# Spreading the source digits by TensorE and making their one-hots on ScalarE, in the score stage of a graph kernel's last pass

## What was changed

The low digits of a unit are loaded as one row on one partition (2 KB). TensorE spreads them: two matmuls with a row of ones as weights and 512 digits as moving data fill two PSUM banks (of turn or pick, by turns), one unit ahead. ScalarE makes the one-hot in two steps, 1 where the distance is 0 and 0 elsewhere: the absolute distance to the partition number, read from PSUM into the new tile ldist, then Relu(1 - distance) into lonet. VectorE's comparison for lonet goes away, that for onet stays, and so do the mask and the sums.

```diff
--- before.py
+++ after.py
@@ -2394,20 +2394,24 @@
 
     width = 2 * PARTS
     with Mem(nc) as m, stage(nc, "hot", "low_hot", "matched", "low_matched", "scored", "masked", "picked", "low_scored", "high_made",
-                             "red_turned", "red_kept", "chosen", "s_kept", *(f"{n}{v}" for n in ("row", "low") for v in range(3))) as (
+                             "red_turned", "red_kept", "chosen", "s_kept", "low_spread", "low_apart", "ones_set",
+                             *(f"{n}{v}" for n in ("row", "low") for v in range(3))) as (
             block, hot, low_hot, matched, low_matched, scored, masked, picked, low_scored, high_made,
-            red_turned, red_kept, chosen, s_kept, *loads):
+            red_turned, red_kept, chosen, s_kept, low_spread, low_apart, ones_set, *loads):
         row, low = loads[0:3], loads[3:6]
         brow = hold(0, 3, BT * P)
         onet = hold(3 * BT * P, 2, BT * P)
         lrow = hold(5 * BT * P, 3, LB * BLK)
         lonet = hold(5 * BT * P + 3 * LB * BLK, 2, LB * BLK)
+        ldist = hold(5 * BT * P + 5 * LB * BLK, 1, LB * BLK)
+        lones = m.sb("q_lones", [1, P], BF16)
         highi = m.sb("q_highi", [P, K2, NB], I32)
         high = m.sb("q_high", [P, K2, NB])
         mask = m.sb("q_mask", [P, 2, K2, LB, NT])
         dst = m.sb("q_dst", [P, K2, G, 2])
         red = m.sb("q_red", [HALF, 2, 2, BLK])
         hit, own_hit, turn, pick = (banks[:, n:n + 2, :] for n in range(0, 8, 2))
+        wide_low = (turn, pick)
         hits = hit[:, :, 0:BT * width].rearrange("p v (k g w) -> p v k g w", k=K2, g=U)
         own_hits = own_hit[:, :, 0:LB * K2 * NT].rearrange("p v (k b w) -> p v k b w", k=K2, b=LB)
 
@@ -2417,8 +2421,8 @@
             blocks = low_row.rearrange("(b g) e -> b (g e)", g=LB)
             for v in range(units):
                 if v >= 3:
-                    sp.wait_ge(low_hot, v - 2)
-                sp.dma_start(lrow[:, v % 3, :], blocks[v:v + 1].broadcast_to([P, LB * BLK])).then_inc(low[v % 3], 16)
+                    sp.wait_ge(low_spread, v - 2)
+                sp.dma_start(lrow[0:1, v % 3, :], blocks[v:v + 1]).then_inc(low[v % 3], 16)
                 if v < UNITS:
                     if v >= 3:
                         sp.wait_ge(hot, v - 2)
@@ -2426,7 +2430,20 @@
 
         @block.tensor
         def _(pe):
+            def spread(v):
+                if v >= 2:
+                    pe.wait_ge(low_apart, v - 1)
+                pe.wait_ge(low[v % 3], 16 * (v // 3 + 1))
+                for w in range(2):
+                    last = pe.matmul(wide_low[v % 2][:, w, :], lones[:], lrow[0:1, v % 3, w * 512:(w + 1) * 512], start=True, stop=True)
+                last.then_inc(low_spread, 1)
+
+            pe.wait_ge(ones_set, 1)
+            spread(0)
+            spread(1)
             for v in range(units):
+                if v and v + 1 < units:
+                    spread(v + 1)
                 pe.wait_ge(low_hot, v + 1)
                 if v >= 2:
                     pe.wait_ge(picked, v - 1)
@@ -2463,6 +2480,15 @@
 
         @block.scalar
         def _(act):
+            for v in range(units):
+                act.wait_ge(low_spread, v + 1)
+                if v:
+                    act.wait_ge(low_hot, v)
+                act.activation(ldist[:, 0, :], wide_low[v % 2].rearrange("p w f -> p (w f)"), ACT.Abs, bias=c.part[:, 0:1], scale=-1.0).then_inc(low_apart, 1)
+                if v >= 2:
+                    act.wait_ge(low_matched, v - 1)
+                act.wait_ge(low_apart, v + 1)
+                act.activation(lonet[:, v % 2, :], ldist[:, 0, :], ACT.Relu, bias=c.ones[:, 0:1], scale=-1.0).then_inc(low_hot, 1)
             for q in range(2):
                 act.wait_ge(red_turned, q + 1)
                 act.copy(red[:, q], turn[0:HALF, q, :].rearrange("p (h e) -> p h e", h=2)).then_inc(red_kept, 1)
@@ -2473,10 +2499,6 @@
         @block.vector
         def _(dve):
             def prepare(v):
-                if v >= 2:
-                    dve.wait_ge(low_matched, v - 1)
-                dve.wait_ge(low[v % 3], 16 * (v // 3 + 1))
-                dve.tensor_scalar(lonet[:, v % 2, :], lrow[:, v % 3, :], c.part[:, 0:1], None, ALU.is_equal).then_inc(low_hot, 1)
                 if v < UNITS:
                     if v >= 2:
                         dve.wait_ge(matched, v - 1)
@@ -2498,6 +2520,7 @@
                 dve.wait_ge(picked, v + 1)
                 dve.tensor_reduce(source[:, :, v * LB:(v + 1) * LB, :].squeeze(3), mask[:, v % 2], AX.X, ALU.add).then_inc(low_scored, 1)
 
+            dve.memset(lones[:], 1.0).then_inc(ones_set, 1)
             dve.tensor_scalar(highi[:], e.block_src[:], P.bit_length() - 1, None, ALU.arith_shift_right).then_inc(high_made, 1)
             dve.wait_ge(high_made, 1)
             dve.tensor_copy(high[:], highi[:]).then_inc(high_made, 1)
```

## The computation

```python
def _gat_conv(x, W, a_src, a_dst, b, src, dst, n):
    xw = x @ W
    e = leaky_relu((xw @ a_src)[src] + (xw @ a_dst)[dst], 0.2)   # this sum, for every edge
    m = segment_max(e, dst, num_segments=n)
    ex = exp(e - m[dst])
    s = segment_sum(ex, dst, num_segments=n)
    alpha = ex / (s[dst] + 1e-16)
    return segment_sum(alpha[:, None] * xw[src], dst, num_segments=n) + b
```

## Where the time went without the edit

| what | value |
|---|---|
| time, median of 3 runs | 3017.9 us (3016.88 to 3020.28) |
| profiled execution, its own time | 3016.96 us |
| span of that execution in the trace | 3015.1 us |
| busy over the span: PE, PEld, DVE, ACT, POOL | 78%, 58%, 46%, 36%, 45% |
| score stage: first and last lonet one-hot begin (L2479) | 2203.49 and 2313.55 us |
| the same for the unit that follows the 44th (no onet there) | 2308.05 us |
| end of the stage's last reduction (L2499) | 2315.70 us |
| ScalarE idle ahead of its first work in the stage | 120.24 us |

### Its profile

One profiled execution on the slowest core, in us unless ns is written; L12 is line 12 of the kernel. 1 busy time (PEld: TensorE's weight loads), 2 busy tenths in 40 slices (PEclk: granted clock), 3 DMA queues, 4 the chain that ended last, 5 costly groups with the idle time before them and its releaser, 6 DMA issues. The chain is left out here.

```text
span 3015.1 us, 43933 instructions
## 1 busy us (share of the span) xinstructions
PE 2354.3 (78%) x11888; PEld 1751.8 (58%) x11888; DVE 1391.4 (46%) x3386; ACT 1079.0 (36%) x2865; POOL 1368.0 (45%) x1389
## 2 busy tenths in 40 slices
PE   3899636767677998999994787876755788874996
PEld 3465324545455777888873454654545677653675
DVE  6655336666666220000006112333267666655677
ACT  2422224444441211333232454345400665542320
POOL 1122377777730060000006677777564677775300
PEclk8999868788778899999996899887955999997998
DMA  5256444444421024766654433335386344434101
GB/s 187 85 166 204 151 112 112 115 118 114 113 57 30 1 85 150 223 197 214 201 163 135 133 105 105 106 105 190 101 292 220 114 132 129 125 116 140 48 1 43
DMA packets 253055, 387.42 MB, mean 128 GB/s; under 512 B 67037, under 2 KB 180777, under 8 KB 252844
## 3 DMA queue, kind: packets, MB, share of 16 engines
q0 software_dynamic: 63360, 178.37, 20.4%
q1 hardware_dynamic: 142592, 155.24, 16.3%
q10 hardware_dynamic: 46892, 51.32, 5.1%
HBM read 315.47 MB, written 69.35 MB: 128 GB/s over the span
## 5 line engine op out<-in xcount | busy, mean ns | idle before, releaser
L1135 POOL DMA_INDIRECT store<-rows,e_bsrc x392 | 395.9, 1010 | 203.5 <-issue 103.6
L1399 POOL DMA_INDIRECT at_rows<-values,e_brow x392 | 390.1, 995 | 139.7 <-issue 93.5
L2603 POOL DMA_INDIRECT cm_rows<-rows,e_bsrc x392 | 374.0, 954 | 140.4 <-issue 97.5
L1475 PE MATMUL at_part<-at_msg,store 128*128 128x265 f32 x880 | 278.9, 463 | 84.1 <-DVE at_msg L1630 48.9
L2706 PE MATMUL cm_part<-cm_rows,cm_one 128*128 x880 | 256.2, 429 | 91.5 <-SPq L2610 70.1
L1160 PE MATMUL banks<-ag_msg,ag_one 128*128 128x258 f32 x880 | 230.1, 400 | 73.7 <-issue 39.3
L1475 PEld LDWEIGHTS at_part<-at_msg,store 128*128 128x128 f32 x880 | 184.4, 225 | 155.0 <-DVE at_msg L1630 77.8
L2706 PEld LDWEIGHTS cm_part<-cm_rows,cm_one 128*128 128x128 f32 x880 | 171.7, 209 | 159.3 <-issue 138.0
L2868 DVE TENSOR_TENSOR store<-store,cm_part 128x256 f32 x220 | 92.5, 420 | 363.9 <-PE cm_part L2706 333.5
L2186 POOL DMA_INDIRECT je_y<-expert_out,slots x50 | 48.9, 978 | 465.9 <-issue 463.7
L1160 PEld LDWEIGHTS banks<-ag_msg,ag_one 128*128 128x128 f32 x880 | 166.7, 197 | 122.8 <-issue 51.3
(11 more groups left out here) (637 smaller groups left out, 4087.4 us busy)
## 6 DMA issues: line engine op xcount, KB each, us to landing
x_w<-in_L_ffn_W1p SPq DMA_DIRECT2D x32, 1024.0 KB
x_w<-in_L_ffn_W2p SPq DMA_DIRECT2D x32, 1024.0 KB, 5.2
values<-p_hv ACTq DMA_DIRECT2D x25, 1088.0 KB, 4.8
p_brow<-local_row SPq DMA_DIRECT2D x44, 320.0 KB, 3.6
xn_acc<-local_row SPq DMA_DIRECT2D x44, 320.0 KB
xn_acc<-low_row SPq DMA_DIRECT2D x49, 256.0 KB
expert_in<-z_z POOLq DMA_DIRECT2D x7, 1024.0 KB
at_rows<-values,e_brow POOLq DMA_INDIRECT x392, 2.8
```

What stands on the lines that cost most here:

```text
L1135: pool.indirect_dma_start(rows[:, b % slots, k, :], None, table, bass.IndirectOffsetOnAxis(index[:, k, b:b + 1], 0)).then_inc(gathered[b % ...
L1399: pool.indirect_dma_start(rows[:, b % RING, k, :], None, table, bass.IndirectOffsetOnAxis(e.block_row[:, k, b:b + 1], 0)).then_inc(gathere ...
L1475: last = pe.matmul(part[:, n % deep, 0:wide], one[:, n // U % 2, k, n % U, :], msg[:, n % 4, k, :], start=(k == 0), stop=(k == K2 - 1))
L2603: pool.indirect_dma_start(rows[:, b % SLOTS, k, :], None, table, bass.IndirectOffsetOnAxis(e.block_src[:, k, b:b + 1], 0)).then_inc(gather ...
```

## Expected

With the clock rising for much of the stage, ScalarE's 2.3 us was to decide, at about 2.45 us a unit: 120 us plus 1 at the start, minus 112, given as 8 us slower, 3025 us, between 3009 and 3044.

## Timing with the edit

The kernel now needs 1.4% more time.

The change made the kernel slower: 3062.5 us median (3060.03 to 3063.9) against 3018.34 us (3016.88 to 3022.11) for the kernel before in the same measurements, a ratio of 1.0143 with a 95% interval from 1.013 to 1.0156. The prediction gave 3025 us and a range up to 3044 us.

What follows compares the result with a forecast made beforehand.

Steps and rivals of the forecast that it cites:

- TensorE's sequence: Score stage, case at half clock: the spread adds about 0.86 us to 2.33, giving 2.8 to 3.2 us a unit, 20 to 40 us slower.
- The step that failed: the clock: TensorE's clock in the stage was expected to rise for much of it, giving about 2.45 us a unit and 3025 us.
- The idle time in TensorE's sequence: TensorE's 0.79 us idle per unit between low and hit matmuls, some of which the spread may fill.
- ScalarE's pair: Two dependent activations on the single ldist, about 1.15 us each: ScalarE needs 2.3 us a unit, 113 us over 49 units.
- What the change was to free: Per unit, 256 of 576 KB off the DMA and 0.49 us off VectorE, which waits 22.8 us for the two spreads.
- The ends of the stage: The first unit starts 1 us later; the last five units lose 0.9 us each, 4 to 5 us in all.
- The case for faster: Activations into bf16 take 1.0 us and TensorE keeps up at full clock: saves some 11 us, 3007 us; chance of faster 0.15.

## Afterwards

### Why the prediction was wrong

The main cause: TensorE was already nearly the limit of the score stage, and the change laid the spread (two matmuls of 512 columns a unit) onto it, where nothing hid it. Low matmuls below are the 24 of a unit with the source one-hot, hit matmuls the 10 with the target one-hot. A unit took 2.39 us before and 3.17 us with the change, 34.6 us over 44 units, of the 44 us by which the median rose. With the spread alone put on TensorE, and VectorE comparing, the unit took the same 3.17 us and the kernel 3056.8 us; with ScalarE's one-hots alone, and the digits spread by DMA, 2.55 us and 3034.4 us.

- **TensorE's sequence: named rightly, and set aside.** The prediction put TensorE at 2.33 us a unit before, idle time included, and the spread at 0.86 us at half clock, and gave 2.8 to 3.2 us and 20 to 40 us slower for that case. Measured were 0.96 us for the spread, 0.1 us more, and 3.17 us a unit. That was the case that came, and the forecast took another for the likelier; the median rose by 44 us, above that case's own 40, as the later start and the last five units (1.7 and 4.8 us) came on top of the 34.6.

- **The step that failed: the clock.** It was argued that TensorE's clock would rise for much of the stage, since other stretches with TensorE as busy ran near full clock; from that came 2.45 us a unit and 3025 us (120 plus 1 minus 112 is 9 us, not the 8 of the sum; that is not what missed). The premise held: just ahead of the stage TensorE was 70% busy (3.50 of 5 us, first line below) at full clock. The conclusion did not. The clock stayed at 0.50, 1.2 GHz, in all windows from 2205 to 2350 us, with TensorE 79% busy in the one from 2230 to 2260. It did not rise either when the spread worked with 128 rows of the array in place of one, nor when another order of the same instructions brought TensorE to 95% (28.57 of 30 us). The windows of the kernel before around the stage, first its start and then its end, show where the clock fell and rose:

```profile
2190.00:2195.00 5.00, 3.50 (x16) 2.31 (x14) 0.00 (x0) 2.20 (x10) 0.00 (x0) 1.00 0.24 80
2195.00:2200.00 5.00, 0.16 (x1) 0.00 (x0) 2.81 (x15) 0.43 (x2) 0.00 (x0) 0.76 0.24 79
2200.00:2205.00 5.00, 0.81 (x24) 0.71 (x24) 1.23 (x3) 0.00 (x0) 3.83 (x4) 0.50 0.85 201
```

```profile
2316.00:2320.00 4.00, 4.00 (x12) 2.69 (x11) 0.00 (x0) 1.05 (x2) 0.00 (x0) 0.50 0.02 4
2320.00:2324.00 4.00, 2.59 (x13) 1.76 (x11) 1.13 (x3) 2.38 (x3) 0.00 (x0) 0.94 0.00 0
```

  It fell where TensorE was idle between two stages (0.16 us busy of 5), and rose only after the f32 matmuls behind the stage, with TensorE busy without a gap for 4 us. The Trainium skill, in "TensorE: Matmul & The Clock Gate", Part 1, says that the gate sets the clock by how busy TensorE has been recently; the fall agrees with it (0.16 of 5 us). The busy time in the profile did not tell whether it would rise here, as it stayed at 0.50 with 95%. What in this stage keeps it low stays open; and what the change would cost at full clock wasn't tried, as no run raised it.

- **The idle time in TensorE's sequence.** The prediction let the spread fill some of the idle 0.79 us ahead of the hit matmuls. It filled hardly any: 0.74 us was left. The prediction did not ask what that time was. The profile before puts most of it to a wait for VectorE, but it is the loading of the tile numbers into registers, 0.58 or 1.23 us a load, which stands in TensorE's instruction stream between the low matmuls and the hits, while the spread stands ahead of the low matmuls. Without the loads the unit took 2.45 us. With the loads kept, and the spread of the unit two ahead issued between the low matmuls and the loads, it took 2.46 us, the idle time over the stage fell from 32.5 to 2.8 us and the kernel took 3028.9 us. So it was the spread's place in TensorE's order, as much as its 0.96 us, that cost the time. The Trainium skill, in "DMA: Bandwidth & Descriptors", Latency and other measured facts, gives a floor of about 600 ns for such a load; the shortest here was 584 ns, but the median was 1,233 ns.

- **ScalarE's pair: sized 0.15 us short.** 2.3 us a unit was forecast, and 2.44 to 2.48 measured wherever ScalarE was the limit: in the two variants of the change with the idle time taken away, and with the digits spread by DMA. The activations were right (1.115 and 1.147 us against 1.15 forecast); what lacked was about 0.09 us from the end of each to the start of the next, which depends on it. The Trainium skill, in "ScalarE: Activation LUTs", What ACT_TABLE_LOAD costs, gives 280 ns + 0.833 ns for each element for an activation with a bias operand, by which an estimate for 1,024 is 1,133 ns; the trace agrees with 1,147 ns. So even with TensorE's order mended the unit is above the old 2.39 us.

- **What the change was to free: nothing that decided.** The DMA share fell from 1.01 to 0.74 and VectorE's waits for the two DMAs from 20.9 to 4.7 us (the 22.8 us of the prediction took in other idle time), but VectorE then waited 25.4 us and 47.6 us for TensorE.

- **The ends of the stage: about right.** The last five units were to lose 4 to 5 us in all, since ScalarE's pair is longer than a unit without hits had been (1.34 us measured); they lost 4.8 us. The first unit was to start 1 us later; it was 1.7 us.

- **The case for faster.** Activations of 1.0 us and TensorE at full clock were to save 11 us. Neither came: 1.115 and 1.147 us, and 0.50.

### What to carry to other kernels

Add up the in-order sequence of the engine that is to take the work on, idle time included, before counting what is taken off the engines that show waits: here TensorE looked 65% busy, but the 0.8 us a unit that it stood idle for register loads were as much a part of the sequence as its matmuls. Price TensorE's part at the clock that the stage has been granted, and count on the higher one only if something in the trace shows these very matmuls running at it. Where an engine loads registers in its own stream, as TensorE did here, put independent work right ahead of the loads, and move it only together with its lead: the spread of the next unit at that place made the unit 4.19 us, that of the unit two ahead 2.46 us.

### What the runs showed of the hardware

- TensorE at 95% busy for 30 us kept a granted clock of 0.50 with bf16 matmuls of 25, 6 and 512 columns.
- A load of five tile numbers into TensorE's registers took 0.58 us in every fourth unit and 1.23 us in the others. TensorE stood idle for 0.24 or 0.89 us with it, and for 0.06 us a unit on average where the spread's matmuls had been issued ahead of it.
- An activation of 1,024 elements that needs the result of the one before it began about 0.09 us behind that one's end (1.24 us from start to start, 1.15 us long).
- VectorE's comparison of 1,024 elements took 0.49 us from bf16 in SBUF and 1.28 us from f32 in PSUM.
